# Causal attention with a ternary layer behind it: maxima 44 items ahead, a new order of the start and of the last pair's tail

## What was changed

The items run 44 ahead of the scores instead of 38, so six more of them stand ahead of step 8, and the last pair's items end three steps sooner. The start gets a new order: VectorE splits the first weights instead of GpSimd, the first turn stands ahead of the statistics of blocks 2 and 3, v of tiles 0 and 1 ahead of norm, both ends of the first projections ahead of the second turn, and ScalarE runs one small exponential ("warm") before the first scores. In every pair the shift of block 3 goes from step 21 to 19, the shift of the next pair's block 1 from 34 to 32, and the v projections of steps 28 and 32 go to 33 and 35. In the last pair the roots of blocks 0 and 1 are taken separately, the work of the first three blocks gets other steps, block 2's transpose and product go from steps 41 and 43 to 46 and 48, and the quantised tile has two buffers (the second is the space of the raw weights).

```diff
--- before.py
+++ after.py
@@ -61,7 +61,7 @@
 PER_BLOCK = BLOCK // P
 UNITS = sum(PER_BLOCK * (b + 1) for b in range(BLOCKS))
 ITEMS = 2 * UNITS
-AHEAD = 38
+AHEAD = 44
 RING = 5
 FIRST = 8
 SPLIT = 31
@@ -84,37 +84,40 @@
 
 
 FIRST_EVENTS = {
-    6: ("sum", 0, 0), 8: ("shift", 0, 2), 9: ("k", 1, 0), 10: ("v", 1, 0), 11: ("q", 1, 0), 12: ("out", 0, 0),
-    13: ("k", 1, 1), 14: ("sum", 0, 1), 16: ("v", 1, 1), 17: ("q", 1, 1), 18: ("out", 0, 1), 19: ("k", 1, 2), 20: ("v", 1, 2),
-    21: ("shift", 0, 3), 22: ("v", 1, 3), 24: ("v", 1, 4), 25: ("q", 1, 2), 26: ("sum", 0, 2), 28: ("v", 1, 5),
-    29: ("k", 1, 3), 30: ("out", 0, 2), 31: ("shift", 1, 0), 33: ("q", 1, 3), 34: ("shift", 1, 1),
+    1: ("v", 0, 6), 2: ("sum", -1, 3), 4: ("out", -1, 3), 5: ("v", 0, 7), 6: ("sum", 0, 0), 8: ("shift", 0, 2),
+    9: ("k", 1, 0), 10: ("v", 1, 0), 11: ("q", 1, 0), 12: ("out", 0, 0), 13: ("k", 1, 1), 14: ("sum", 0, 1),
+    16: ("v", 1, 1), 17: ("q", 1, 1), 18: ("out", 0, 1), 19: ("shift", 0, 3), 20: ("v", 1, 2), 21: ("k", 1, 2),
+    22: ("v", 1, 3), 23: ("k", 1, 3), 24: ("v", 1, 4), 25: ("q", 1, 2), 26: ("sum", 0, 2),
+    29: ("q", 1, 3), 30: ("out", 0, 2), 31: ("shift", 1, 0), 32: ("shift", 1, 1),
+    33: ("v", 1, 5),
 }
 
 
 EVENTS = {
     1: ("v", 0, 6), 2: ("sum", -1, 3), 4: ("out", -1, 3), 5: ("k", 1, 0), 6: ("sum", 0, 0), 8: ("shift", 0, 2),
     9: ("k", 1, 1), 10: ("v", 0, 7), 11: ("q", 1, 0), 12: ("out", 0, 0), 13: ("q", 1, 1), 14: ("sum", 0, 1),
-    16: ("v", 1, 0), 17: ("k", 1, 2), 18: ("out", 0, 1), 19: ("q", 1, 2), 20: ("v", 1, 1), 21: ("shift", 0, 3),
-    22: ("v", 1, 2), 24: ("v", 1, 3), 25: ("k", 1, 3), 26: ("sum", 0, 2), 28: ("v", 1, 4),
-    29: ("q", 1, 3), 30: ("out", 0, 2), 31: ("shift", 1, 0), 32: ("v", 1, 5), 34: ("shift", 1, 1),
+    16: ("v", 1, 0), 17: ("k", 1, 2), 18: ("out", 0, 1), 19: ("shift", 0, 3), 20: ("v", 1, 1), 21: ("q", 1, 2),
+    22: ("v", 1, 2), 24: ("v", 1, 3), 25: ("k", 1, 3), 26: ("sum", 0, 2),
+    29: ("q", 1, 3), 30: ("out", 0, 2), 31: ("shift", 1, 0), 32: ("shift", 1, 1), 33: ("v", 1, 4),
+    35: ("v", 1, 5),
 }
 
 
 LAST_EVENTS = {
-    29: ("qturn", 0, 0), 31: ("prod", 0, 0), 33: ("qturn", 0, 1), 35: ("prod", 0, 1), 41: ("qturn", 0, 2),
-    43: ("prod", 0, 2), 49: ("qturn", 0, 3), 50: ("prod", 0, 3),
+    27: ("qturn", 0, 0), 28: ("prod", 0, 0), 34: ("qturn", 0, 1), 36: ("prod", 0, 1), 46: ("qturn", 0, 2),
+    48: ("prod", 0, 2), 49: ("qturn", 0, 3), 50: ("prod", 0, 3),
 }
 
 
-LAST_ROOTS = {21: (0, 1), 33: (2,), 45: (3,)}
+LAST_ROOTS = {18: (0,), 26: (1,), 34: (2,), 45: (3,)}
 LAST_WORK = {
-    18: ("measure", 0), 20: ("measure", 1), 23: ("invert", 0), 25: ("round", 0), 27: ("clip", 0), 28: ("round", 1),
-    30: ("clip", 1), 32: ("measure", 2), 34: ("invert", 2), 36: ("round", 2), 38: ("clip", 2), 45: ("measure", 3),
-    46: ("invert", 3), 47: ("round", 3), 48: ("clip", 3),
+    16: ("measure", 0), 19: ("invert", 0), 21: ("measure", 1), 22: ("round", 0), 24: ("clip", 0), 27: ("invert", 1),
+    29: ("round", 1), 31: ("clip", 1), 32: ("measure", 2), 35: ("invert", 2), 37: ("round", 2), 39: ("clip", 2),
+    45: ("measure", 3), 46: ("invert", 3), 47: ("round", 3), 48: ("clip", 3),
 }
 LAST_HELP = {
-    24: ("normalise", 0), 25: ("normalise", 1), 26: ("probe", 0), 29: ("probe", 1), 35: ("normalise", 2),
-    37: ("probe", 2), 46: ("normalise", 3), 47: ("probe", 3),
+    20: ("normalise", 0), 23: ("probe", 0), 28: ("normalise", 1), 30: ("probe", 1), 36: ("normalise", 2),
+    38: ("probe", 2), 46: ("normalise", 3), 47: ("probe", 3),
 }
 PER_PAIR = {"k": BLOCKS, "q": BLOCKS, "v": TILES // 4, "shift": BLOCKS, "sum": BLOCKS, "out": BLOCKS,
             "qturn": 0, "prod": 0}
@@ -124,20 +127,21 @@
 
 
 BEFORE = [
-    ("ln", 0), ("stats", 1), ("turn", 0), ("roots", 1), ("k", 0), ("q", 0), ("norm", 1), ("end", "k", 0),
-    ("turn", 1), ("v", 0), ("end", "q", 0), ("k", 1), ("tw", 0), ("items", 0, 4), ("q", 1), ("items", 4, 8),
-    ("end", "k", 1), ("turn", 2), ("v", 1), ("shift", 0), ("end", "q", 1), ("turn", 3), ("k", 2), ("items", 8, 10),
-    ("q", 2), ("items", 10, 12), ("end", "k", 2), ("items", 12, 14), ("unit", 0), ("end", "q", 2),
-    ("items", 14, 16), ("v", 2), ("items", 16, 18), ("unit", 1), ("values", 0), ("items", 18, 20), ("v", 3),
-    ("items", 20, 22), ("unit", 2), ("values", 1), ("items", 22, 24), ("k", 3), ("items", 24, 26), ("shift", 1),
-    ("unit", 3), ("values", 2), ("end", "k", 3), ("items", 26, 28), ("q", 3), ("items", 28, 30), ("end", "q", 3),
-    ("items", 30, 32), ("values", 3), ("items", 32, 34), ("v", 4), ("items", 34, 36), ("unit", 4),
-    ("items", 36, 38), ("v", 5), ("items", 38, 40), ("unit", 5), ("values", 4), ("items", 40, 42), ("v", 6),
-    ("items", 42, 44), ("v", 7), ("items", 44, 46), ("unit", 6), ("values", 5), ("items", 46, 48), ("sum", 0),
-    ("items", 48, 50), ("unit", 7), ("items", 50, 52), ("end", "sum", 0), ("items", 52, 54),
+    ("ln", 0), ("split", 0), ("stats", 1), ("turn", 0), ("stats", 2), ("k", 0), ("roots", 1), ("q", 0), ("v", 0),
+    ("end", "k", 0), ("norm", 1), ("end", "q", 0), ("turn", 1), ("v", 1), ("k", 1), ("tw", 0), ("items", 0, 4),
+    ("warm", 0), ("q", 1), ("items", 4, 8), ("end", "k", 1), ("turn", 2), ("shift", 0), ("end", "q", 1),
+    ("turn", 3), ("k", 2), ("items", 8, 10), ("q", 2), ("items", 10, 12), ("end", "k", 2), ("unit", 0),
+    ("items", 12, 14), ("v", 2), ("end", "q", 2), ("items", 14, 16), ("unit", 1), ("items", 16, 18), ("values", 0),
+    ("items", 18, 20), ("v", 3), ("items", 20, 22), ("unit", 2), ("items", 22, 24), ("values", 1),
+    ("items", 24, 26), ("shift", 1), ("unit", 3), ("items", 26, 28), ("k", 3), ("items", 28, 30), ("values", 2),
+    ("end", "k", 3), ("items", 30, 32), ("q", 3), ("items", 32, 34), ("values", 3), ("end", "q", 3),
+    ("items", 34, 36), ("unit", 4), ("items", 36, 38), ("v", 4), ("items", 38, 40), ("unit", 5),
+    ("items", 40, 42), ("values", 4), ("items", 42, 44), ("v", 5), ("items", 44, 46), ("unit", 6),
+    ("items", 46, 48), ("values", 5), ("items", 48, 50), ("v", 6), ("items", 50, 52), ("v", 7), ("items", 52, 54),
+    ("sum", 0), ("items", 54, 56), ("unit", 7), ("end", "sum", 0), ("items", 56, 60),
 ]
 
-EARLY_ITEMS = [k for e in BEFORE[:BEFORE.index(("unit", 0))] if e[0] == "items" for k in range(e[1], e[2])]
+EARLY_ITEMS = list(range(8))
 
 FIRST_BANK = {("k", 0): "max_0", ("q", 0): "max_1", ("k", 1): "st_1b", ("q", 1): "o", ("q", 2): "o"}
 BESIDE = [e for e in BEFORE if FIRST_BANK.get(e) == "o"]
@@ -323,8 +327,9 @@
 
         pool_chain = sem("pool_chain")
 
-        unclipped, clipped, quant, quantT = (
+        unclipped, clipped, quant_even, quantT = (
             v_sb[0].rearrange("p t c -> p (t c)")[:, BLOCK * n:BLOCK * (n + 1)] for n in range(4))
+        quant = [quant_even, w_raw.rearrange("p n c -> p (n c)")]
 
         ACC_POOL = [PER_BLOCK * (b + 1) - 1 for b in range(BLOCKS)]
         ACC_POOL0 = [sum(ACC_POOL[:b]) for b in range(BLOCKS)]
@@ -616,7 +621,7 @@
                 elif kind == "qturn":
                     pe.wait_ge(quant_done, arg + 1)
                     for r in range(PER_BLOCK):
-                        mm = pe.transpose(last_bank(kind, arg)[:, P * r:P * (r + 1)], quant[:, P * r:P * (r + 1)], ident[:, :])
+                        mm = pe.transpose(last_bank(kind, arg)[:, P * r:P * (r + 1)], quant[arg % 2][:, P * r:P * (r + 1)], ident[:, :])
                     mm.then_inc(filled[kind], 1)
                 elif kind == "prod":
                     pe.wait_ge(twt_done, 1)
@@ -820,6 +825,8 @@
             for e in BEFORE:
                 if e[0] == "ln":
                     take_root(slice(0, PER_BLOCK), 1)
+                elif e[0] == "warm":
+                    act.activation(warm[:, :], eps[:, :], ACT.Exp)
                 elif e[0] == "roots":
                     take_root(slice(PER_BLOCK, TILES), 2)
                 elif e[0] == "turn":
@@ -1012,8 +1019,10 @@
                                                  ).then_inc(inv_done, len(bs))
 
             def clear_quant(b):
-                dve.wait_ge(filled["qturn"], b) if b else None
-                dve.memset(quant[:, :], 0.0)
+                if b >= 2:
+                    dve.wait_ge(filled["qturn"], b - 1)
+                dve.wait_ge(w_done, PAIRS)
+                dve.memset(quant[b % 2][:, :], 0.0)
 
             def round_off(b):
                 ts = block_tiles(b)
@@ -1041,7 +1050,7 @@
                 number = unclipped[:, :].bitcast(I32)
                 dve.wait_ge(probe_done, b + 1)
                 link(dve.tensor_tensor(number, unclipped[:, :], unclipped[:, :], ALU.is_equal))
-                dve.copy_predicated(quant[:, :], number, clipped[:, :]).then_inc(quant_done, 1)
+                dve.copy_predicated(quant[b % 2][:, :], number, clipped[:, :]).then_inc(quant_done, 1)
                 x2 = x_sb[:, ts.start:ts.stop, :]
                 bias = fbias_sb[:, :].rearrange("p (o d) -> p o d", o=1).to_broadcast((P, PER_BLOCK, DIM))
```

(7 more changed lines are left out.)

## The program it belongs to

```python
def attn(x, Wq, Wk, Wv, Wo, bo):             # x: 1 x 2048 x 128, 16 heads of 64
    q, k, v = heads(x @ Wq), heads(x @ Wk), heads(x @ Wv)
    logits = einsum('nhid,nhjd->nhij', q, k) / sqrt(64) + causal
    return merge(einsum('nhij,nhjd->nhid', softmax(logits), v)) @ Wo + bo

def ffn(x, ternary_weight, bias, act_scale):
    scale = maximum(act_scale, 1e-5)
    x_dq = nan_to_num(clip(round(x / scale), -127, 127) * scale)
    return einsum('bsi,oi->bso', x_dq, ternary_weight - 1.0) + bias

x = x + attn(layernorm(x), ...)
x = x + ffn(layernorm(x), ...)
```

## The kernel as it stood

| | |
|---|---|
| median of 3 runs | 909.8 us (908.03 to 909.81) |
| profiled execution | 909.66 us, span 907.9 us |
| TensorE matmul busy | 847.5 us (93%) |
| VectorE busy | 742.6 us (82%) |
| GpSimd busy | 493.2 us (54%) |
| ScalarE busy | 418.6 us (46%) |
| chain that ended last | PE 63%, DVE 21%, issue 8%, ACT 4%, POOL 2% |

### One profiled run, no edit

One profiled execution on the slowest core, in us unless ns is written; L12 is line 12 of the kernel. 1 busy time (PEld: TensorE's weight loads), 2 busy tenths in 40 slices (PEclk: granted clock), 3 DMA queues, 4 the chain that ended last, 5 costly groups with the idle time before them and its releaser, 6 DMA issues.

```text
span 907.9 us, 12855 instructions
## 1 busy us (share of the span) xinstructions
PE 847.5 (93%) x3929; PEld 501.7 (55%) x3929; DVE 742.6 (82%) x1752; ACT 418.6 (46%) x620; POOL 493.2 (54%) x476
## 2 busy tenths in 40 slices
PE   4798999999999999999999999999999999999884
PEld 2555555556555555656566555556565555655443
DVE  7667989787877888888878888889887889868875
ACT  3544444445445434445444454445444444434561
POOL 6655446644466446654467346654367444575460
PEclk9899999999999999999999999999999999999896
DMA  3111110101101120101101120111101011100000
GB/s 94 26 36 34 29 61 21 33 12 24 24 13 50 25 69 2 44 12 24 25 13 49 24 71 2 27 30 24 24 13 27 13 49 45 24 13 0 1 24 23
DMA packets 20228, 26.25 MB, mean 29 GB/s; under 512 B 3264, under 2 KB 11456, under 8 KB 19648
## 3 DMA queue, kind: packets, MB, share of 16 engines
q1 hardware_dynamic: 20160, 25.44, 10.9%
HBM read 3.28 MB, written 1.05 MB: 5 GB/s over the span
## 4 chain that ended last, share of the span: by engine, by line
PE 63%; DVE 21%; issue 8%; ACT 4%; POOL 2%; DMA 1%; DVEq 0%; SPq 0%; ACTq 0%; POOLq 0%
PE o_ps L677 18%; PE max L640 12%; PE st L656 10%; PE st L659 10%; DVE part_max L915 5%; PE misc L614 2%; ACT probs L801 2%; DVE misc L898 2%; DVE junk L921 2%; DVE part_max L920 2%; PE misc L589 2%; POOL acc L1206 2%; DVE acc L942 2%; DVE recip L890 1%; PE misc L564 1%
## 5 line engine op out<-in xcount | busy, mean ns | idle before, releaser
L1206 POOL TENSOR_TENSOR acc<-acc,probs 128x512 f32<-128x512 f32 (+5 forms) x256 | 335.5, 1310 | 217.2 <-ACT probs L801 202.7
L801 ACT ACTIVATE probs<-st 128x1024 f32<-128x1024 f32 (+1 forms) x320 | 281.0, 895 | 361.7 <-PE st L659 356.3
L915 DVE TENSOR_REDUCE part_max<-max 128x1 f32<-128x512 f32 x383 | 253.9, 680 | 45.8 <-PE max L640 43.4
L677 PE MATMUL o_ps<-probs,v 128*64 128x512 f32 (+3 forms) x1280 | 272.0, 544 | 2.5 <-POOL probs L1181 2.4
L946 DVE TENSOR_TENSOR acc<-acc,probs 128x512 f32<-128x512 f32 (+1 forms) x192 | 152.8, 796 | 7.4 <-POOL probs L1181 3.8
L677 PEld LDWEIGHTS o_ps<-probs,v 128*64 128x64 f32 x1280 | 77.2, 136 | 128.0 <-issue 86.6
L1202 POOL TENSOR_TENSOR acc<-probs 128x512 f32<-128x512 f32 (+2 forms) x32 | 54.0, 1689 | 102.5 <-ACT probs L801 102.5
L1181 POOL TENSOR_SCALAR_AFFINE_SELECT probs<-probs 128x256 f32<-128x256 f32 x128 | 58.9, 460 | 56.8 <-ACT probs L801 56.6
L920 DVE TENSOR_REDUCE part_max<-max 128x1 f32<-128x384 f32 (+1 forms) x187 | 76.8, 411 | 6.6 <-PE max L640 6.5
L921 DVE CUSTOM_DVE_ANT_0 junk<-max,mask_qk 128x128 f32<-128x128 f32 x251 | 70.7, 282 | 7.9 <-PE max L640 6.8
L656 PE MATMUL st<-qx_1a,kx_1a 128*128 128x512 f32 (+2 forms) x160 | 61.0, 381 | 2.4 <-DMA qy_1b<-shift 2.1
(11 more groups left out here) (192 smaller groups left out, 1342.2 us busy)
## 6 DMA issues: line engine op xcount, KB each, us to landing
v<-xn SPq DMA_DIRECT2D x4, 1024.0 KB, 5.2
kx_0a<-kx_0a SPq DMA_DIRECT2D x16, 128.0 KB, 2.3
kx_0b<-kx_0b SPq DMA_DIRECT2D x16, 128.0 KB, 2.3
kx_1a<-kx_1a SPq DMA_DIRECT2D x16, 128.0 KB, 2.2
kx_1b<-kx_1b SPq DMA_DIRECT2D x16, 128.0 KB, 2.3
x_sb<-in_L_attn_x SPq DMA_DIRECT2D x4, 256.0 KB, 3.6
qy_0a<-qx_0a SPq DMA_DIRECT2D x8, 128.0 KB
qy_0b<-qx_0b SPq DMA_DIRECT2D x8, 128.0 KB
```

Source lines behind the costliest of these rows:

```text
L677: mm = pe.matmul(o_ps[HEAD * h:HEAD * (h + 1), c0:BLOCK], v_sb[pair.parity][:, j, HEAD * h:HEAD * (h + 1)], probs[u % RING][:, h, c0:BLOCK ...
L801: act.activation(probs[u % RING][:, :, c0:BLOCK], st_ps[u % 2][:, :, c0:BLOCK], ACT.Exp, scale=SCALE).then_inc(probs_done, 1)
L915: dve.tensor_reduce(part_max[:, b, row, ch:ch + 1], logits[:, :], AX.X, ALU.max).then_inc(max_taken, 1)
L1206: pool.tensor_tensor(to[:, :, c0:BLOCK], to[:, :, c0:BLOCK], probs[u % RING][:, heads, c0:BLOCK], ALU.add).then_inc(acc_pool, 1)
```

## Expected

The prediction took TensorE to set the pace in the middle, with more to gain at the end; 1 + 2 + 3 + 1 + 1 + 1 - 1, about 8 us, gave 902 us, between 893 and 909, with chance 0.78 of faster.

## On the chip

Faster: a run takes 1.2% less time than it did.

The changed kernel takes 897.86 us (median, 896.98 to 898.2) against 908.91 us of the kernel before (907.95 to 909.81): a ratio of 0.9877, interval 0.986 to 0.9894, or 11.05 us less. The profiled execution took 896.98 us with a span of 894.6 us.

The account below looks back on a forecast made before the run.

Parts of the forecast that it names:

- the sum of 8 us: All terms together, middle, last pair, clock and start less the separate roots: 1 + 2 + 3 + 1 + 1 + 1 - 1.
- Middle pairs: Between 130 and 800 us: maxima further ahead and moved v take part of 7.0 us of TensorE waits; 1 us gain.
- v behind the shifts: Middle: v moved from step 28 to steps behind the shifts, counted with the maxima further ahead in one 1 us gain.
- The shift's wait for its DMA: Last pair, block 3's score matmul: shift at step 19 instead of 21 should remove a 2.1 us wait; 2 us gain.
- The quant transpose's wait: Last pair, blocks 0 and 2: 4.4 us of waits for VectorE, of which 3 us gained; the final block's 7.8 stays.
- The clock: Granted clock 0.85 from 840 to 850 us; with fewer gaps before it some 1 us returns.
- Block 2's transpose behind the last sum: End: takes 0.63 us and a gap from in front of the last sum, its product mostly hidden before; 1 us gain.
- The start: Earlier turns and exp table loaded ahead, against VectorE's weight split and six more items before step 8; net gain 1 us.
- Separate roots: Last pair, roots of blocks 0 and 1: one more change of activation tables on ScalarE; 1 us loss.

## Review

### Why the prediction was right

Forecast were 902 us, between 893 and 909, and faster; measured were 897.86 us. Direction and range were right, the sum of 8 us was 3 us short, and several of its terms were not what they were called. That the total came out so near is in part luck: a loss of some 4 us that was counted as a gain, and a gain of 7.5 us that was put at 1 partly cancelled.

**The main cause.** The same matmuls stand in a span with 11.8 us less idle time of TensorE (60.4 us before, 48.6 us after). It went in two places: maxima 44 instead of 38 items ahead, and the last pair's tables. With 44 ahead alone the kernel took 904.2 us: the six middle pairs fell from 623.8 to 616.3 us and the last pair by 3.0 us, while the start, with the six items in one lump at its end, became about 5 us longer (161.7 us to the second pair, in one profile, instead of 156.0 to 157.2). The last pair's new tables with their second quant tile, alone, gave 905.08 us against 909.19 us, and putting the old tables into the changed kernel cost 6.2 us (904.07 us). With the new order of the start the six items cost nothing that stands out of the scatter (155.1 to 158.1 us). The new places of v and shift lose: with the old ones the changed kernel takes 893.67 us, 4.2 us less.

**Middle pairs: 1 us forecast, 4.0 us found.** The prediction bounded this by TensorE's waits for maxima in the middle, 7.0 us, and took 1 us of them. That term was mis-sized twice, and the two errors have opposite signs. Maxima further ahead, as the only change, are worth 7.5 us there: step 4 of a pair falls from 4.10 to 3.63 us and step 16 from 5.12 to 4.63 us in the odd pairs and 4.18 us in the even ones. In that run the wait before v for the division on VectorE fell from 2.5 to 1.3 us and that for maxima from 7.0 to 3.8 us; with a new wait of 1.9 us for VectorE's ky all waits there went from 10.8 to 7.0 us. No single wait held all of it; a shift of the maxima against the events changes which VectorE work meets in a step, and a row of one wait doesn't price that. The rest, about 3.7 us of the 7.5, lies in no wait that the trace lists and was not taken apart.

**v behind the shifts: forecast as part of that 1 us, found as a loss.** At step 28 TensorE waited for VectorE to divide and take a maximum. In the changed kernel it idles there, 1.05 us in one go, and the step takes 5.26 us as it did with v in it. At step 35, which has no such wait, v adds 0.72 us. v put back to steps 28 and 33 gave 895.22 us and odd pairs of 103.4 instead of 104.1 us. The rest of the loss in the middle is shift and q changing places at steps 19 and 21: even pairs take 102.5 us so and 102.0 us the old way, because VectorE's copies of q (1.4 us) now stand ahead of a maximum that TensorE needs one step later.

**The shift's wait for its DMA: 2 us forecast from its place at step 19; the wait went, and the place was not needed for it.** With the shift left at 21 and the other changes in, the last pair is as short (92.53 against 92.47 us). The shift's copy on ScalarE stood behind a table load (1.28 us) and the root of blocks 0 and 1 in the same step. Roots placed one step later, behind the copy, removed the wait even as the only change to the kernel before, where the median then moved by only 0.5 us (907.81 against 908.28 us). The prediction had read the DMA as the cause and not asked what ScalarE did ahead of it. The Trainium skill, "ScalarE: Activation LUTs", section "What ACT_TABLE_LOAD costs", gives about 1283 ns for the load and about 1380 ns of drain; the trace agrees with the load and shows no such drain before or behind it (exponential to 835.37 us, load from 835.38 us for 1.28 us, root at 836.68 us).

**The quant transpose's wait: 3 us forecast, right in place and size; one of its three reasons fell.** The prediction named block 0's chain pulled forward, a third step between clip and transpose, and VectorE free of maxima sooner. The clip of block 0 at step 24 instead of 27 lies ahead of the division of the step-26 sum. The wait of 3.25 us is gone; with the old tables in the changed kernel it is 3.2 us again. Maxima that end sooner did not do it: with 44 ahead alone the transposes still waited 12.1 us in all. The first two reasons were changed together and not parted.

**The clock: 1 us forecast, two stretches found.** In the kernel before, behind the shift's wait of 2.15 us and the quant transpose's of 3.25 us, TensorE ran at 1.2 GHz for some 3 us each, and its 512-column score matmuls took 0.43 instead of 0.23 us. In the changed kernel the last pair runs at 2.4 GHz up to its last exponential. So a wait there cost more than its own length. The two waits together are 5.4 us of the 8.7 us by which the last pair became shorter; I put the rest down to the slow stretches (half of twice 3 us, an estimate) and the six items that now stand in the start, less a new wait of 1.7 us for an exponential. The Trainium skill, "TensorE: Matmul & The Clock Gate", Part 1, says that the clock follows how busy the array has been; the rows agree (0.50 behind waits of 2.15 and 3.25 us, 1.00 behind one of 1.71 us with the maxima 44 ahead alone).

**Block 2's transpose behind the last sum: 1 us forecast, 0.7 us lost.** All four kernels with the new tables took 26.4 us or more behind the start of the last exponential, those with the old ones 25.6 to 25.8 us. The prediction took the transpose and the gap in front of the last sum to be the cost. The gap was VectorE's: before as after, its clip of block 2 (now 869.10 to 873.2 us) stands ahead of the last addition, and the sum now waits 2.8 us for that. In VectorE's order the clip only went one step later, from 38 to 39. So the sum starts 5.4 us behind the start of the last exponential instead of 4.8 us, and from there to the end it is 21.0 us against 20.9: the 0.7 us are the later sum, and taking the product out of the way behind it gained nothing that shows.

**The start: 1 us forecast, nothing found that the scatter doesn't hold.** The profiles show 1.4 us less, and starts of the same code differ by up to 3 us. Six more items in the old order cost about 5 us, with waits of TensorE for maxima and 6.7 us at 1.2 GHz among them; with the new order that loss is gone. No run has the new order with 38 items ahead, so the two are not parted.

**Separate roots: 1 us taken back; the loss stands elsewhere.** No run isolates this, but the trace places it. Waits of TensorE for exponentials in the last part grew from 0.3 to 2.0 us, and none of them follows right behind the roots of blocks 0 and 1 (821.28 and 837.45 us). The long one, 1.68 us up to 862.20 us, stands behind the root of block 2, for which ScalarE loads its table, waits for VectorE's statistics and only then gets back to exponentials (861.12 us):

```profile
859.04 0.30 ACT L779 ACTIVATE root<-mean_var,columns 128x4 f32<-128x4 f32 x1 [1.47 <-DVE mean_var L976]
```

The kernel before with the new tables alone has the same wait (1.69 us), and with the old tables it is 0.3 us. The prediction had no term for block 2's root.

### What to carry to other kernels

A table that is moved as a whole hides losers beside winners: here 4.2 us were given away by moves that no wait asked for. An event that stands in a wait for another engine was free here (5.26 us with and without v); ask before moving it which engine ends that step, and whether the step it goes to has any slack. When a DMA ends a wait, follow it back to the engine that made its data, and look at what stands ahead in that engine's queue.

### What the runs showed of the hardware that was not expected

A wait of 2.15 us, with TensorE busy before and after it, was followed by a stretch of about 3 us at half clock (0.50 from 840 to 843 us). The same happened behind a wait of 3.25 us (0.50 from 857 to 860 us). Behind a wait of 1.71 us, in the kernel with the maxima 44 ahead alone, the clock stayed at 1.00.
